# First feed-forward of a two-layer kernel: the first matmul turned round, its four transposes left out, sixteen gathers ahead, results written over the gathered rows

## The chip, the cores and the metric

The kernel runs on one core of a Trainium2 chip. The metric is the device time of one execution in microseconds (us). TensorE is called PE here, its weight loads PEld, VectorE DVE, ScalarE ACT, GpSimd POOL, SyncE SP; SPq is SP's queue of transfers.

## The reference

Two layers, each of the form x = x + attention(layernorm(x)) * silu(feedforward(layernorm(x))). T = 2048 tokens of D = 128 numbers, float32. The change touches only the feed-forward of the first layer, an expert-choice mixture:

```python
E, S, D, M, K = 48, 4, 128, 128, 32           # W1 (E,S,D,M), W2 (E,S,M,K)
cap = int(1.5 * T / E)                        # 64 tokens for each expert
vals, idx = jax.lax.top_k((xf @ Wr.T).T, cap)
w = jax.nn.softmax(vals, axis=-1)
xg = xf[idx]                                  # the gather
h = gelu(einsum('ecd,esdm->ecsm', xg, W1) + b1[:, None])   # "up"
y = einsum('ecsm,esmk->ecsk', h, W2) + b2[:, None]         # "down"
y = y.reshape(E, cap, D) * w[..., None]
out = zeros_like(xf).at[idx.reshape(-1)].add(y.reshape(-1, D))   # the scatter
```

## The kernel before

The instructions of each engine are written out by hand in one order per engine, with semaphores between them; there is no scheduler. In order of time: loads and first layernorm (to about 18 us), the first attention in 16 steps i (to 121 us), the first feed-forward (121 to 199 us), the join of the layers and the projections of the second layer, and the second attention with the second feed-forward woven in (to the end). DVE finds the 64 tokens of each expert during attention steps 0 to 10; in step `SLOT_STEP` = 12 PE turns the list of slots, and DVE makes the index columns `g_idx` and `s_idx` from it.

The feed-forward works on 24 pairs p of experts, 2 x 64 token rows a pair. `xg[:, p]` holds the gathered rows of a pair (a place of its own for each of the 24), `w1r` is a ring of 12 places for the 512 KB of W1 of a pair. A pair goes through these steps:

- POOL, L496: `gather(p)`, an indirect DMA from `xn_rows`. Six gathers go first, then one ahead of each scatter.
- PE, L698: `spread(p)`, one transpose of `xg[:, p]`; DVE, L1233: `lift(p)` copies it out as `xgT`.
- PE, L706: `up(p)`, two matmuls, one for each expert: `xgT` (64 columns) stands, the expert's W1 with 512 columns moves. The two stand in the two halves of the array's columns (column groups). Tokens are then the rows of the result. For float32 the trace has two weight loads and two matmul passes to each matmul.
- ACT, L1535: copies the result to `hb`. PE, L716: `turn_h(p)`, four transposes of `hb`. DVE, L1248: `bias_h(p)` adds b1 and writes `hg`. ACT, L1529: Gelu in place.
- PE, `down(p)`: L729, a matmul that brings b2; L733, eight matmuls with `hg` standing (128 rows x 64 columns) and W2 (32 columns) moving, again four in each column group.
- DVE, L1239: `scale_y(p)` multiplies by the softmax weight, into `y_sb[:, p % 4]`. POOL, L508: the scatter, an indirect DMA that adds to `acc_rows`; it waits for the scatter two before it.

PE's order is up(p), spread(p+1), turn_h(p-1), down(p-2); DVE's is lift(p+1), bias_h(p-1), scale_y(p-2); ACT's is copy(p), gelu(p-1). POOL's order is gather(p+6), scatter(p). SP loads W1 of pair p into the ring when up(p-12) is done, and after the last scatter it reads `acc_rows` back (L384), which everything later waits for.

Of the kernel before, what the change touches and what calls it, by code (L numbers as in the profile page):

```python
# [5 lines left out]
def build(nc, a, out):  # L6
# [3 lines left out]
    ALU = mybir.AluOpType  # L10
    ACT = mybir.ActivationFunctionType
# [3 lines left out]
    B, S, D = x_dram.shape  # L15
    P = 128
# [4 lines left out]
    NS, KY = a["L0_ffn_W2"].shape[1], a["L0_ffn_W2"].shape[3]  # L21
    CAP = int(1.5 * T / E0)
    NP = E0 // 2
    RING = 12
# [23 lines left out]
    for u in range(8):  # L48
        UNITS += [(u // 2, 1, 4 + 2 * (u % 2)), (u // 2, 1, 5 + 2 * (u % 2)), (2 * (u // 4), 2, u % 4)]
    NU = len(UNITS)  # L50
    SLOT_STEP = 12
    AHEAD = NU + 8
    FFN0 = 11
    OUT0 = FFN0 + 3 * NSORT + 1
# [15 lines left out]
    with ctx:  # L70
        def sb(name, shape, dt=fp32):
            return ctx.enter_context(nc.sbuf_tensor(name, shape, dt))
# [19 lines left out]
        ident = sb("ident", [P, P])  # L92
# [33 lines left out]
        w_col = sb("w_col", [P, NP])  # L126
# [12 lines left out]
        w1r = sb("w1r", [P, RING, 2 * NS, P])  # L139
        w2s = sb("w2s", [P, E0 * NS, KY])  # L140
        b1_in = sb("b1_in", [96, 2, P])
        b1T = sb("b1T", [P, E0 * NS])
        pairind = sb("pairind", [2, P])
        b2p = mem1[0:2, S:S + NP * D].rearrange("p (n d) -> p n d", d=D)
        xg = mem1[:, 5 * S:5 * S + NP * D].rearrange("p (n d) -> p n d", d=D)
        xgT = sb("xgT", [P, 2, P])
        hb = sb("hb", [P, 2, 512])
        hg = sb("hg", [P, 2, 512])
        y_sb = sb("y_sb", [P, 4, D])
        w1r_flat = w1r[:, :, :, :].rearrange("p a b c -> p (a b c)")  # L150
        w2s_flat = w2s[:, :, :].rearrange("p a b -> p (a b)")
        accs = w1r_flat[:, 0:NACC * T].rearrange("p (a t d) -> p a t d", a=NACC, d=D)
# [30 lines left out]
        def stack(side, g):  # L183
# [6 lines left out]
        f_sb = w2s_flat[:, T:2 * T].rearrange("p (t d) -> p t d", d=D)  # L190
        acc_sb = hb
        smallW = sb("smallW", [P, E1, 6])
        xs_in = y_sb
        xlT = sb("xlT", [P, P])
        hs = hg
        ys_sb = sb("ys_sb", [P, 2, D])
# [26 lines left out]
        pS = pb("pS", [P, 2, S])  # L223
        pT = pb("pT", [P, 2, 512])
        pM = pb("pM", [P, 512])
        pH = pb("pH", [P, 512])
# [20 lines left out]
                 "s_u s_um s_msp s_mt s_mte s_mrow s_s1 s_e1 s_sel s_pv1 s_ace s_tr1 s_rd1 s_nrm s_ve_b "  # L247
                 "s_pos s_te s_wj s_fa s_fae s_fb s_fbe s_relu s_fc s_fce s_al s_als s_gate "
                 "s_fin2 s_perm s_btr s_bte s_mscr s_ot s_ote s_pj1 s_fin1 s_vz s_vo s_smw s_lnb "
                 "s_xgt s_xge s_h s_hr s_ht s_hbias s_gelu s_y s_ysc s_accz s_sum s_sum_pool s_out").split()  # L250
        sm = {n: sem(n) for n in names}
        s_x = [sem(f"s_xin{c}") for c in range(4)]
        s_g = [sem(f"s_gat{i}") for i in range(4)]
# [1 line left out]
        s_sc = [sem(f"s_sc{i}") for i in range(2)]  # L255
# [8 lines left out]
        acc_t = acc_rows.rearrange("(a t p) d -> p a t d", p=P, a=NACC)  # L264
        w1_v = a["L0_ffn_W1"].rearrange("e s d m -> d (e s) m")
        w2_v = a["L0_ffn_W2"].rearrange("e s m k -> m (e s) k")

        def q_bank(c):

# [192 lines left out]
        def _(pool):  # L462
# [24 lines left out]
                               in_=pairind[:, :].rearrange("r (e c) -> r e c", e=2), compare_op=ALU.not_equal, fill=1.0,  # L487
# [5 lines left out]
            def gather(p):  # L493
                if p >= 4:
                    pool.wait_ge(s_g[p % 4], 16 * (p // 4))
                pool.indirect_dma_start(out=xg[:, p, :], out_offset=None, in_=xn_rows,  # L496
                                        in_offset=bass.IndirectOffsetOnAxis(ap=g_idx[:, p:p + 1], axis=0),
                                        ).then_inc(s_g[p % 4], 16)
            for p in range(6):
                gather(p)  # L500
            pool.wait_ge(sm["s_accz"], 16 * NACC)
            for p in range(NP):
                if p + 6 < NP:
                    gather(p + 6)
                pool.wait_ge(sm["s_ysc"], p + 1)
                if p >= 2:
                    pool.wait_ge(s_sc[p % 2], 16 * (p // 2))
                pool.indirect_dma_start(out=acc_rows,  # L508
                                        out_offset=bass.IndirectOffsetOnAxis(ap=s_idx[:, p:p + 1], axis=0),
                                        in_=y_sb[:, p % 4, :], in_offset=None,  # L510
                                        compute_op=ALU.add).then_inc(s_sc[p % 2], 16)

            def build_v(g):
# [37 lines left out]
            for n in range(NG * NSTEP + 2):  # L551
# [22 lines left out]
        def _(pe):  # L574
# [13 lines left out]
            for j in range(4):  # L588
                last = nc.tensor.transpose(pT[:, 0, j * P:j * P + P], w_in[:, j, :], ident[:, :])
# [6 lines left out]
            for j in range(2):  # L596
                last = nc.tensor.transpose(pM[:, 64 + 96 * j:160 + 96 * j], b1_in[:, j, :], ident[0:96, 0:96])
# [4 lines left out]
            last = nc.tensor.transpose(pM[:, 272:272 + 6 * E1], small_in[:, :], ident[0:6 * E1, 0:6 * E1])  # L602
# [97 lines left out]
            def up(p):  # L700
                pe.wait_ge(sm["s_xge"], p + 1)
                pe.wait_ge(s_w1[p % RING], 16 * (p // RING + 1))
                if p >= 2:
                    pe.wait_ge(sm["s_hr"], p - 1)
                for e in range(2):
                    last = nc.tensor.matmul(pS[64 * e:64 * e + 64, p % 2, 0:512], xgT[:, p % 2, 64 * e:64 * e + 64],  # L706
                                            w1r[:, p % RING, NS * e:NS * e + NS, :], start=True, stop=True)
                last.then_inc(sm["s_h"], 1)

            def turn_h(p):  # L710

                pe.wait_ge(sm["s_hr"], p + 1)
                if p >= 2:
                    pe.wait_ge(sm["s_hbias"], p - 1)
                for s in range(NS):
                    last = nc.tensor.transpose(pS[:, p % 2, 512 + P * s:512 + P * s + P], hb[:, p % 2, P * s:P * s + P], ident[:, :])  # L716
                last.then_inc(sm["s_ht"], 1)

            def down(p):
                pe.wait_ge(sm["s_gelu"], p + 1)  # L720
                if p == 0:
                    pe.wait_ge(sm["s_b2load"], 16)
                    pe.wait_ge(sm["s_w2load"], 64)
                    pe.wait_ge(sm["s_cc"], 4)
                    pe.wait_ge(sm["s_fin"], NT)
                if p >= 2:
                    pe.wait_ge(sm["s_ysc"], p - 1)
                yb = (pM, pH)[p % 2]
                nc.tensor.matmul(yb[:, 0:D], pairind[:, :], b2p[:, p, :], start=True, stop=False,  # L729
                                 skip_group_check=True)  # L730
                for n in range(2 * NS):
                    e, s = n // NS, n % NS
                    last = nc.tensor.matmul(yb[64 * e:64 * e + 64, KY * s:KY * s + KY],  # L733
                                            hg[:, p % 2, 64 * n:64 * n + 64], w2s[:, (2 * p + e) * NS + s, :],
                                            start=False, stop=(n == 2 * NS - 1), skip_group_check=True)
                last.then_inc(sm["s_y"], 1)

            spread(0)
            for p in range(NP):
                up(p)  # L740
                if p + 1 < NP:
                    spread(p + 1)
                if p:
                    turn_h(p - 1)
                if p >= 2:
                    down(p - 2)
            turn_h(NP - 1)
            down(NP - 2)
            down(NP - 1)

# [236 lines left out]
        def _(dve):  # L987
# [246 lines left out]

            def scale_y(p):
                dve.wait_ge(sm["s_y"], p + 1)
                if p >= 4:
                    dve.wait_ge(s_sc[p % 2], 16 * (p // 2 - 1))
                nc.vector.tensor_scalar(y_sb[:, p % 4, :], (pM, pH)[p % 2][:, 0:D], w_col[:, p:p + 1], None,  # L1239
                                        ALU.mult).then_inc(sm["s_ysc"], 1)  # L1240

            lift(0)
            def bias_h(p):
                dve.wait_ge(sm["s_ht"], p + 1)
                if p >= 2:

                    dve.wait_ge(sm["s_y"], p - 1)
                nc.vector.tensor_tensor(hg[:, p % 2, :].rearrange("p (e s c) -> p e s c", e=2, s=NS),  # L1248
                                        pS[:, p % 2, 512:1024].rearrange("p (s e c) -> p e s c", s=NS, e=2),
                                        b1T[:, 2 * NS * p:2 * NS * (p + 1)].rearrange("p (e s) -> p e s", e=2)  # L1250
                                        .unsqueeze(3).to_broadcast([P, 2, NS, 64]), ALU.add).then_inc(sm["s_hbias"], 1)

            for p in range(NP):
                if p + 1 < NP:
# [224 lines left out]
        def _(act):  # L1479
# [36 lines left out]
            for i in range(NT):  # L1516
# [6 lines left out]
                if i == CAP // 8 + 1:  # L1523
                    act.wait_ge(sm["s_wn"], 1)
                    nc.scalar.activation(slot_m[:, :], slot_v[:, :], ACT.Exp, bias=slot_s[:, 0:1],
                                         accum_out=slot_s[:, 1:2]).then_inc(sm["s_we"], 1)
            def gelu_h(p):
                act.wait_ge(sm["s_hbias"], p + 1)
                nc.scalar.activation(hg[:, p % 2, :], hg[:, p % 2, :], ACT.Gelu).then_inc(sm["s_gelu"], 1)  # L1529

            for p in range(NP):
                act.wait_ge(sm["s_h"], p + 1)
                if p >= 2:
                    act.wait_ge(sm["s_ht"], p - 1)
                nc.scalar.copy(hb[:, p % 2, :], pS[:, p % 2, 0:512]).then_inc(sm["s_hr"], 1)  # L1535
                if p:
                    gelu_h(p - 1)
            gelu_h(NP - 1)


            def silus(b):
                for c in (2 * b, 2 * b + 1):
# [169 lines left out]
```

## Time and profile before

| | us |
|---|---|
| median of 3 runs | 628.88 |
| lowest and highest run | 628.68, 635.64 |
| span of the profiled execution | 628.4 |
| PE busy | 523.0 (83%) |
| DVE busy | 402.8 (64%) |
| ACT busy | 319.0 (51%) |
| POOL busy | 165.9 (26%) |

The span is the time from the first to the last instruction of the one execution that the profiler recorded. No time of its own is given for that execution; the span is 0.3 us under the lowest run and 0.5 us under the median, and that is what lies around it. Shares are averages over stages that differ, so the stage of the change is to be read by itself.

### The profile page before, as it was taken

How to read it: one execution, taken by the hardware profiler on the slowest of the kernel's cores; microseconds unless marked ns; L12 is line 12 of the kernel's file. 1: busy time of each engine (PE TensorE's matmuls, PEld its weight loads, DVE VectorE, ACT ScalarE, POOL GpSimd, SP SyncE). 2: the span in 40 equal slices, each digit the busy share in tenths (PEclk: the TensorE clock that was granted, in tenths of full speed). 3: DMA queues.
4: the chain of work that ended last, by engine and by line, in shares of the span. 5: the costliest groups of instructions: out<-in, count | busy, mean ns of one | idle time of the engine just before them, and what ended most of it. 6: DMA issues, size and time to landing. Idle time of an engine off the chain costs nothing. (4 is left out here: it accounts for less than half of the span.)

```text
span 628.4 us, 10229 instructions
## 1 busy us (share of the span) xinstructions
PE 523.0 (83%) x3597; PEld 297.1 (47%) x3597; DVE 402.8 (64%) x840; ACT 319.0 (51%) x622; POOL 165.9 (26%) x183
## 2 busy tenths in 40 slices
PE   3988859899983064597699999999999999999893
PEld 3556648556552023173233555545555455564321
DVE  6389934244441778169867878778777787875135
ACT  2443434454431164334057576666666667666663
POOL 2000001268884424001155202112021110211663
PEclk9999979999997575755579999999999999999986
DMA  4999930199335972121101101201112011000112
GB/s 124 291 282 143 235 86 8 55 223 217 43 44 93 313 201 108 67 110 80 56 26 55 67 27 36 79 13 67 37 29 81 16 59 44 17 6 13 27 39 71
DMA packets 100424, 56.34 MB, mean 90 GB/s; under 512 B 29924, under 2 KB 95742, under 8 KB 99198
## 3 DMA queue, kind: packets, MB, share of 16 engines
q1 hardware_dynamic: 95126, 50.45, 30.7%
q0 software_dynamic: 5248, 5.25, 5.1%
q8 instruction: 29, 0.48, 0.3%
q14 instruction: 21, 0.17, 0.1%
HBM read 40.38 MB, written 15.27 MB: 89 GB/s over the span
## 5 line engine op out<-in xcount | busy, mean ns | idle before, releaser
L1638 ACT ACTIVATE qk_mem<-pT 128x512 f32<-128x512 f32 (+3 forms) x320 | 147.8, 493 | 113.4 <-PE pT L870 107.9
L1332 DVE TENSOR_REDUCE negm<-pS 128x1 f32<-128x640 f32 (+3 forms) x128 | 128.8, 1020 | 24.4 <-PE pS L848 23.0
L845 PE MATMUL pS<-w1r 72*128 72x512 bf16 (+3 forms) x384 | 109.2, 361 | 10.1 <-DMA w1r<-k_scr 6.6
L870 PE MATMUL pT<-w1r 75*128 75x512 bf16 (+3 forms) x320 | 102.4, 336 | 3.8 <-DMA w1r<-m_scr 1.9
L558 POOL TENSOR_SCALAR_AFFINE_SELECT qk_mem<-qk_mem 128x512 f32<-128x512 f32 x64 | 42.7, 667 | 220.9 <-ACT qk_mem L1638 193.8
L885 PE MATMUL pM<-qk_mem,xnT 128*32 128x512 f32 (+3 forms) x768 | 83.6, 506 | 6.0 <-ACT qk_mem L1638 2.5
L1328 DVE TENSOR_REDUCE negm<-pS 128x2 f32<-128x256 f32 (+1 forms) x64 | 52.4, 819 | 13.3 <-PE pS L848 13.2
L848 PE MATMUL pS<-causal,identb 128*128 128x128 bf16 x256 | 58.3, 237 | 0.0
L845 PEld LDWEIGHTS pS<-w1r 72*128 72x128 bf16 x384 | 38.4, 107 | 29.6 <-DMA w1r<-k_scr 7.5
L496 POOL DMA_INDIRECT mem<-xn_rows,g_idx x24 | 23.6, 984 | 108.3 <-DVE s_idx L1212 101.3
L870 PEld LDWEIGHTS pT<-w1r 75*128 75x128 bf16 x320 | 32.4, 103 | 36.6 <-ACT qk_mem L1638 23.4
L508 POOL DMA_INDIRECT acc_rows<-y_sb,s_idx x24 | 37.9, 1577 | 21.8 <-DVE y_sb L1239 15.1
L848 PEld LDWEIGHTS pS<-causal,identb 128*128 128x128 bf16 x256 | 27.0, 106 | 23.4 <-issue 7.1
L1513 ACT ACTIVATE mem<-pS,nbias 128x1024 f32<-128x1024 f32 x16 | 17.9, 1117 | 30.6 <-DVE nbias L1164 30.6
L648 PE MATMUL pS<-qk_mem 128*128 128x512 f32 x64 | 31.0, 611 | 0.9 <-DVE v_sb L1138 0.9
L706 PE MATMUL pS<-w1r,xgT 128*64 128x512 f32 x96 | 30.1, 613 | 0.9 <-DVE xgT L1233 0.9
L1629 ACT ACTIVATE qk_mem<-pS 128x1024 f32<-128x1024 f32 (+3 forms) x32 | 23.8, 785 | 13.3 <-PE pS L870 12.9
L1439 DVE TENSOR_TENSOR hg<-pH,s_tile 128x512 f32<-128x512 f32 x23 | 15.9, 692 | 22.1 <-PE pH L905 22.1
L885 PEld LDWEIGHTS pM<-qk_mem,xnT 128*32 128x32 f32 x768 | 15.9, 108 | 28.7 <-issue 17.2
L658 PE MATMUL pT<-ident,mem 128*128 128x128 f32 x128 | 18.1, 287 | 13.6 <-ACT mem L1513 13.6
L911 PEld LDWEIGHTS pH<-s_sb,hg 128*128 128x128 f32 x184 | 22.3, 191 | 14.4 <-issue 14.4
L905 PEld LDWEIGHTS pH<-xlT,s_sb 128*128 128x128 f32 x184 | 22.3, 191 | 12.9 <-issue 12.9
(278 smaller groups left out, 852.3 us busy)
## 6 DMA issues: line engine op xcount, KB each, us to landing
w1r<-in_L_ffn_W_dram SPq DMA_DIRECT2D x24, 512.0 KB, 5.2
w1r<-q_scr SPq DMA_DIRECT2D x24, 192.0 KB
w1r<-k_scr SPq DMA_DIRECT2D x24, 192.0 KB
acc_rows<-s_sb SPq DMA_DIRECT2D x4, 1024.0 KB, 10.1
w1r<-acc_rows SPq DMA_DIRECT2D x16, 256.0 KB, 5.1
w2s<-in_L_ffn_W_dram SPq DMA_DIRECT2D x4, 768.0 KB, 13.1
mem<-in_L_ffn_w_dram SPq DMA_DIRECT2D x1, 2048.0 KB, 10.0
mem<-in_L_ffn_w_dram SPq DMA_DIRECT2D x8, 256.0 KB, 6.5
```

The source lines that it names most:

```text
L508: pool.indirect_dma_start(out=acc_rows, out_offset=bass.IndirectOffsetOnAxis(ap=s_idx[:, p:p + 1], axis=0), in_=y_sb[:, p % 4, :], in_offs ...
L558: pool.affine_select(out=blk_, in_=blk_, compare_op=ALU.is_ge, fill=0.0, base=0, pattern=[[0, GH], [1, P]], channel_multiplier=-1).then_in ...
L648: last = nc.tensor.matmul(pS[:, i % 2, h * 512:h * 512 + 512], qT[:, i * P:i * P + P], kT[:, b * S + h * 512:b * S + h * 512 + 512], start ...
L706: last = nc.tensor.matmul(pS[64 * e:64 * e + 64, p % 2, 0:512], xgT[:, p % 2, 64 * e:64 * e + 64], w1r[:, p % RING, NS * e:NS * e + NS, :] ...
L845: last = nc.tensor.matmul(pS[:, u % 2, at:at + w], stack(0, g)[0:KQ, h, qt * P:qt * P + P], stack(1, g)[0:KQ, h, k0:k0 + w], start=True, s ...
L848: last = nc.tensor.matmul(pS[:, u % 2, at + w - P:at + w], identb[:, :], causal[:, :], start=False, stop=True)
L870: nc.tensor.matmul(bank, stack(1, g)[0:KM, j, kt * P:kt * P + P], stack(0, g)[0:KM, j, q0:q0 + cols], start=True, stop=True).then_inc(sm[" ...
L885: last = nc.tensor.matmul(pM[32 * j:32 * j + 32, q0 - qc * 512:q0 - qc * 512 + cols], v_ext[:, g % 2, kt, j, :], pr1[:, n % 2, j, 0:cols], ...
L1328: nc.vector.tensor_reduce(negm[:, j:j + 2, qt], pS[:, u % 2, :].rearrange("p (a k) -> p a k", a=2)[:, :, 0:keys], AX.X, ALU.max, negate=Tr ...
L1332: nc.vector.tensor_reduce(negm[:, j, qt:qt + 1], pS[:, u % 2, 0:keys], AX.X, ALU.max, negate=True).then_inc(sm["s_um"], 1)
L1629: nc.scalar.activation(pr1[:, n % 2, 2 * a:2 * a + 2, 0:cols], pS[:, a, :].rearrange("p (j q) -> p j q", j=2)[:, :, 0:cols], ACT.Exp, scal ...
L1638: nc.scalar.activation(pr1[:, n % 2, j, 0:cols], pT[:, j % 2, 0:cols], ACT.Exp, scale=SC1).then_inc(sm["s_e1"], 1)
```

## The change

`up(p)` becomes eight matmuls, one for each expert and each of its four W1 matrices: the W1 matrix (128 x 128) stands, and the 64 columns of `xgT` of its expert move. The result has M as its rows already, so the copy to `hb` (ACT) and the four transposes (PE) go. `bias_h` reads the result of `up` directly. PSUM places of the result and SBUF places of `h` are now four in turn (`h_bank`, `h_out`) instead of two. Sixteen gathers go ahead of the first scatter, the other eight one ahead of every second scatter; the slots are turned one attention step earlier. `scale_y` writes its result over `xg[:, p]`, and the scatter reads there, so `scale_y` no longer waits for a scatter. `xs_in`, which shared its place with `y_sb`, has its own.

```diff
-    SLOT_STEP = 12
+    SLOT_STEP = 11
+    AHEAD0 = 16
...
+        def h_bank(p):
+            return pS[:, p % 2, 512 * (p // 2 % 2):512 * (p // 2 % 2) + 512]
+        def h_out(p):
+            return (hg, hb)[p // 2 % 2][:, p % 2, :]
...
-            for p in range(6):
+            for p in range(AHEAD0):
                 gather(p)
             pool.wait_ge(sm["s_accz"], 16 * NACC)
             for p in range(NP):
-                if p + 6 < NP:
-                    gather(p + 6)
+                if p % 2 and AHEAD0 + p // 2 < NP:
+                    gather(AHEAD0 + p // 2)
                 pool.wait_ge(sm["s_ysc"], p + 1)
...
-                                        in_=y_sb[:, p % 4, :], in_offset=None,
+                                        in_=xg[:, p, :], in_offset=None,
...
             def up(p):
                 pe.wait_ge(sm["s_xge"], p + 1)
                 pe.wait_ge(s_w1[p % RING], 16 * (p // RING + 1))
-                if p >= 2:
-                    pe.wait_ge(sm["s_hr"], p - 1)
-                for e in range(2):
-                    last = nc.tensor.matmul(pS[64 * e:64 * e + 64, p % 2, 0:512], xgT[:, p % 2, 64 * e:64 * e + 64],
-                                            w1r[:, p % RING, NS * e:NS * e + NS, :], start=True, stop=True)
+                if p >= 4:
+                    pe.wait_ge(sm["s_hbias"], p - 3)
+                for n in range(2 * NS):
+                    e = n // NS
+                    last = nc.tensor.matmul(h_bank(p)[:, 64 * n:64 * n + 64], w1r[:, p % RING, n, :],
+                                            xgT[:, p % 2, 64 * e:64 * e + 64], start=True, stop=True)
...
-            def turn_h(p):
-                pe.wait_ge(sm["s_hr"], p + 1)
-                if p >= 2:
-                    pe.wait_ge(sm["s_hbias"], p - 1)
-                for s in range(NS):
-                    last = nc.tensor.transpose(pS[:, p % 2, 512 + P * s:512 + P * s + P], hb[:, p % 2, P * s:P * s + P], ident[:, :])
...
             def scale_y(p):
                 dve.wait_ge(sm["s_y"], p + 1)
-                if p >= 4:
-                    dve.wait_ge(s_sc[p % 2], 16 * (p // 2 - 1))
-                nc.vector.tensor_scalar(y_sb[:, p % 4, :], (pM, pH)[p % 2][:, 0:D], w_col[:, p:p + 1], None,
+                nc.vector.tensor_scalar(xg[:, p, :], (pM, pH)[p % 2][:, 0:D], w_col[:, p:p + 1], None,
...
             def bias_h(p):
-                dve.wait_ge(sm["s_ht"], p + 1)
-                if p >= 2:
-                    dve.wait_ge(sm["s_y"], p - 1)
+                dve.wait_ge(sm["s_h"], p + 1)
+                if p >= 4:
+                    dve.wait_ge(sm["s_y"], p - 3)
...
             for p in range(NP):
-                act.wait_ge(sm["s_h"], p + 1)
-                if p >= 2:
-                    act.wait_ge(sm["s_ht"], p - 1)
-                nc.scalar.copy(hb[:, p % 2, :], pS[:, p % 2, 0:512]).then_inc(sm["s_hr"], 1)
-                if p:
-                    gelu_h(p - 1)
-            gelu_h(NP - 1)
+                act.wait_ge(sm["s_hbias"], p + 1)
+                nc.scalar.activation(h_out(p), h_out(p), ACT.Gelu).then_inc(sm["s_gelu"], 1)
```

## Rows read from the trace of the kernel before

**Rows 1.** Busy time by engine in two stretches, granted PE clock, DMA share, GB/s

```profile
121.00:196.00 75.00, 69.79 (x652) 42.20 (x650) 32.29 (x73) 31.66 (x50) 53.68 (x41) 1.00 0.59 121
196.00:206.00 10.00, 0.00 (x0) 0.00 (x0) 0.54 (x1) 0.00 (x0) 0.98 (x1) 0.50 0.68 171
```

**Rows 2.** Timeline of PE, one pair; start, length (us), line, shapes, count

```profile
162.11 0.74 PE L733 MATMUL pM<-w2s,hg 128*64 128x32 f32 x13
162.63 0.64 PE L706 MATMUL pS<-w1r,xgT 128*64 128x512 f32 x1
...
163.84 0.33 PE L698 MATMUL pT<-ident,mem 128*128 128x128 f32 x1
164.01 0.60 PE L716 MATMUL pS<-ident,hb 128*128 128x128 f32 x4
164.54 0.48 PE L729 MATMUL pH<-mem,pairind 2*128 2x128 f32 x2
164.95 0.56 PE L733 MATMUL pH<-w2s,hg 128*64 128x32 f32 x8
```

**Rows 3.** Timeline of PE, end of the attention and the first two pairs

```profile
119.10 2.05 PE L671 MATMUL pH<-v_sb,mem 128*128 128x128 f32 x16 [0.72 <-ACT mem L1522]
120.99 0.27 PE L698 MATMUL pT<-ident,mem 128*128 128x128 f32 x1
121.79 1.08 PE L706 MATMUL pS<-w1r,xgT 128*64 128x512 f32 x4 [0.53 <-DVE xgT L1233]
122.80 0.33 PE L698 MATMUL pT<-ident,mem 128*128 128x128 f32 x1
123.51 1.08 PE L706 MATMUL pS<-w1r,xgT 128*64 128x512 f32 x4 [0.38 <-DVE xgT L1233]
```

**Rows 4.** L805, 8 columns moving: timeline, durations (ns), and that stretch's clock

```profile
271.82 0.98 PEld L805 LDWEIGHTS pT<-cenT,xnT 128*128 128x128 f32 x4 [0.17 <-issue]
```
```profile
L805 PEld LDWEIGHTS pT<-cenT,xnT x32: 333/333/338, 271.8 to 283.9; 128*128 128x128 f32 x32
```
```profile
260.00:280.00 20.00, 17.80 (x71) 12.49 (x71) 11.26 (x12) 6.88 (x9) 0.00 (x0) 0.51 0.23 84
```

**Rows 5.** Timeline of PE, PEld and DVE at the end of the stage

```profile
189.47 0.48 PE L729 MATMUL pH<-mem,pairind 2*128 2x128 f32 x2
189.88 0.80 PEld L733 LDWEIGHTS pH<-w2s,hg 128*64 128x64 f32 x16
...
190.72 0.42 PEld L716 LDWEIGHTS pS<-ident,hb 128*128 128x128 f32 x4
...
190.83 0.35 DVE L1239 TENSOR_SCALAR y_sb<-pH,w_col 128x128 f32<-128x128 f32 x1 [0.56 <-PE pH L733]
...
192.68 0.35 DVE L1239 TENSOR_SCALAR y_sb<-pM,w_col 128x128 f32<-128x128 f32 x1 [0.57 <-PE pM L733]
...
192.83 0.48 PE L729 MATMUL pH<-mem,pairind 2*128 2x128 f32 x2 [0.19 <-ACT hg L1529]
...
194.19 0.35 DVE L1239 TENSOR_SCALAR y_sb<-pH,w_col 128x128 f32<-128x128 f32 x1 [1.16 <-PE pH L733]
```

**Rows 6.** Timeline: POOL's gather and scatters, the stalled spread, SP's first read-back

```profile
182.05 0.99 POOL L496 DMA_INDIRECT mem<-xn_rows,g_idx  x1 [0.31 <-issue]
...
193.31 1.55 POOL L508 DMA_INDIRECT acc_rows<-y_sb,s_idx  x1 [0.30 <-DVE y_sb L1239]
195.43 1.55 POOL L508 DMA_INDIRECT acc_rows<-y_sb,s_idx  x1 [0.57 <-issue]
```
```profile
183.21 0.33 PE L698 MATMUL pT<-ident,mem 128*128 128x128 f32 x1 [1.98 <-DMA mem<-xn_rows,g_idx]
```
```profile
198.76 0.37 SPq L384 DMA_DIRECT2D w1r<-acc_rows  x1
```

**Rows 7.** Timeline: the weights of the slots, and PE's value matmuls of step 10

```profile
92.68 0.28 DVE L1200 TENSOR_SCALAR slots<-slot_m,slot_s 48x128 f32<-48x128 f32 x1
...
98.37 1.95 PE L671 MATMUL pM<-v_sb,mem 128*128 128x128 f32 x16
```

More of the change, by code:

```diff
@@ L148, in build @@
         hg = sb("hg", [P, 2, 512])
-        y_sb = sb("y_sb", [P, 4, D])
+        xs_in = sb("xs_in", [P, 4, D])
         w1r_flat = w1r[:, :, :, :].rearrange("p a b c -> p (a b c)")
@@ L192, in build @@
         smallW = sb("smallW", [P, E1, 6])
-        xs_in = y_sb
         xlT = sb("xlT", [P, P])
@@ L249, in build @@
                  "s_fin2 s_perm s_btr s_bte s_mscr s_ot s_ote s_pj1 s_fin1 s_vz s_vo s_smw s_lnb "
-                 "s_xgt s_xge s_h s_hr s_ht s_hbias s_gelu s_y s_ysc s_accz s_sum s_sum_pool s_out").split()
+                 "s_xgt s_xge s_h s_hbias s_gelu s_y s_ysc s_accz s_sum s_sum_pool s_out").split()
         sm = {n: sem(n) for n in names}
@@ L702, in up @@
                 pe.wait_ge(s_w1[p % RING], 16 * (p // RING + 1))
-                if p >= 2:
-                    pe.wait_ge(sm["s_hr"], p - 1)
-                for e in range(2):
-                    last = nc.tensor.matmul(pS[64 * e:64 * e + 64, p % 2, 0:512], xgT[:, p % 2, 64 * e:64 * e + 64],
-                                            w1r[:, p % RING, NS * e:NS * e + NS, :], start=True, stop=True)
-                last.then_inc(sm["s_h"], 1)
-            def turn_h(p):
-                pe.wait_ge(sm["s_hr"], p + 1)
-                if p >= 2:
-                    pe.wait_ge(sm["s_hbias"], p - 1)
-                for s in range(NS):
-                    last = nc.tensor.transpose(pS[:, p % 2, 512 + P * s:512 + P * s + P], hb[:, p % 2, P * s:P * s + P], ident[:, :])
-                last.then_inc(sm["s_ht"], 1)
+                if p >= 4:
[4 more added lines that the diff above has]
+                                            xgT[:, p % 2, 64 * e:64 * e + 64], start=True, stop=True)
+                last.then_inc(sm["s_h"], 1)
             def down(p):
@@ L733, in down @@
                     last = nc.tensor.matmul(yb[64 * e:64 * e + 64, KY * s:KY * s + KY],
-                                            hg[:, p % 2, 64 * n:64 * n + 64], w2s[:, (2 * p + e) * NS + s, :],
+                                            h_out(p)[:, 64 * n:64 * n + 64], w2s[:, (2 * p + e) * NS + s, :],
                                             start=False, stop=(n == 2 * NS - 1), skip_group_check=True)
@@ L742, in _ @@
                     spread(p + 1)
-                if p:
-                    turn_h(p - 1)
                 if p >= 2:
                     down(p - 2)
-            turn_h(NP - 1)
             down(NP - 2)
@@ L1243, in bias_h @@
             def bias_h(p):
-                dve.wait_ge(sm["s_ht"], p + 1)
-                if p >= 2:
-                    dve.wait_ge(sm["s_y"], p - 1)
[L1248 to L1251, printed above, removed]
+                dve.wait_ge(sm["s_h"], p + 1)
+                if p >= 4:
+                    dve.wait_ge(sm["s_y"], p - 3)
+                nc.vector.tensor_tensor(h_out(p).rearrange("p (n c) -> p n c", n=2 * NS),
+                                        h_bank(p).rearrange("p (n c) -> p n c", n=2 * NS),
+                                        b1T[:, 2 * NS * p:2 * NS * (p + 1)].unsqueeze(2).to_broadcast([P, 2 * NS, 64]),
+                                        ALU.add).then_inc(sm["s_hbias"], 1)
             for p in range(NP):
@@ L1526, in _ @@
                                          accum_out=slot_s[:, 1:2]).then_inc(sm["s_we"], 1)
-            def gelu_h(p):
+            for p in range(NP):
                 act.wait_ge(sm["s_hbias"], p + 1)
-                nc.scalar.activation(hg[:, p % 2, :], hg[:, p % 2, :], ACT.Gelu).then_inc(sm["s_gelu"], 1)
-            for p in range(NP):
-                act.wait_ge(sm["s_h"], p + 1)
-                if p >= 2:
-                    act.wait_ge(sm["s_ht"], p - 1)
-                nc.scalar.copy(hb[:, p % 2, :], pS[:, p % 2, 0:512]).then_inc(sm["s_hr"], 1)
-                if p:
-                    gelu_h(p - 1)
-            gelu_h(NP - 1)
+                nc.scalar.activation(h_out(p), h_out(p), ACT.Gelu).then_inc(sm["s_gelu"], 1)
             def silus(b):
```

## The prediction

> **What bounds the kernel now.** I read three views in this order: the busy time of each engine by stretch, the timeline of PE inside one pair, and the timeline of all engines at the end of the stage. The first shows that from 121 to 196 us PE is busy 69.79 of 75 us at the full clock, 2.4 GHz (granted 1.00), with POOL next at 53.68 [rows 1]. The second shows why: the pairs follow each other with no idle time on PE. From the first L733 matmul of one pair to that of the next is 162.11 to 164.95, so **2.84 us a pair** [rows 2]. Its parts: down until the next up 0.52 (162.11 to 162.63), up until spread 1.21, spread 0.17, the four transposes 0.53, the b2 matmul 0.41 (together 2.84) [rows 2]. DVE (32.29) and ACT (31.66) are each busy under half of the stretch [rows 1]. POOL needs 0.99 + 0.31 for a gather and 1.55 + 0.30 for a scatter, 3.15 us a pair while both are issued, more than PE's 2.84; so gathers fall behind, and PE has one visible stall of 1.98 us for them [rows 6]. The third view is what the stage hands on: last scale_y 194.19, last scatter 195.43, first read-back 198.76, and everything later hangs on that [rows 5, 6]. The sum below is therefore one date: when does that read-back go out after the change.
>
> **The new up, the term that decides.** It removes four transposes (0.53 us a pair) and puts 16 weight loads of 128 x 128 with 16 passes of 64 columns in the place of 4 loads of 64 columns with 4 passes of 512. The trace has the same standing tile in float32 twice. L671 loads 128 x 128 for every pass of 128 columns: from its first of 16 to the next matmul behind them it takes 119.10 to 120.99, 1.89 us, that is 17 times 0.111 (16 and one load that nothing hides) [rows 3]. Is 0.111 the load or the stream of 128 columns? L805 tells: only 8 columns move there, and still four loads take (0.98 - 0.333) / 3 = 0.216 us each, at a granted clock of 0.51, the 1.2 GHz level [rows 4]; at the full clock that is 0.108. So the load sets the pace, and halving the columns that move saves next to nothing. Bounds: 17 x 0.108 = 1.84 and 1.89; I take **1.86 us**, 0.109 a load. The old up took 1.21 while it also drained.
>
> **The overlap that goes.** Old up stands in column groups, as down does, so its first group starts while down's second group is still running: 0.52 after down's start [rows 2]. A standing tile of 128 columns needs both groups to be done. The row for that is at the end of the stage, where the transposes follow down directly: 189.88 to 190.72, 0.84 us [rows 5]. I take 0.84; the other end is 0.52.
>
> **The rest of a pair.** b2 until down's eight: 0.41 [rows 2]. Spread until b2: the last of the four transposes starts 0.33 after the first (they are 0.11 apart), and b2 is 0.53 after the first [rows 2], so 0.20. New pair: 0.41 + 0.84 + 1.86 + 0.20 = **3.31 us**, against 2.84. The transposes give back 0.53, the old up's 1.21 goes too, but 1.86, the lost 0.32 and 0.03 at spread take more.
>
> **What lies beside PE.** ACT loses 24 copies, DVE nothing; both were under PE and stay so. From spread's matmul to the next up is 0.71 (122.80 to 123.51) [rows 3], well under the 1.45 of down in between. Bias and Gelu of pair p-1 have a whole pair's time. The removed waits (scale_y on a scatter, up on the ACT copy) were not the last to end. The two waits added (up and bias_h on the pair four earlier) are long met; nothing is queued behind them. POOL: a pair now costs 1.85 + 0.65 = 2.50 while gathers remain, under 3.31, so it waits for PE, and the stalls for gathers go. SP's W1 loads depend on up(p-12) and get more time. Sixteen gathers at 1.30 are 21 us, spent beside the attention, on a POOL that is idle there. Turning the slots one step earlier: they are complete at 92.96, and PE reaches the place at about 100.3 (98.37 + 1.95) [rows 7], so I cost it at nothing; were they late, DVE would hold the row maximum and with it each attention step behind it, and a wait of a few us would be added in full.
>
> **The date.** up(0) starts at 121.79 as before. Three ups with 0.71 between them: 121.79 + 3 x 1.86 + 2 x 0.71 = 128.79; then 0.20 + 0.41 + 0.84 to up(3) at 130.24; 20 pairs of 3.31 to up(23) at 196.44. b2 of pair 21 follows 1.86 - 0.11 + 0.20 later, 198.39. Then the chain of the last pairs, from the rows: b2 to scale_y 1.36 (189.47 to 190.83), scale_y to the last b2 2.00 (190.83 to 192.83), of which 0.2 is a wait for the last transposes, so 1.80, and again 1.36 (192.83 to 194.19) [rows 5]: last scale_y at **202.91**, before 194.19. PE alone would be ready earlier (198.39 + 2 x 1.25 = 200.89 for the last b2, against 201.55), so this chain counts. The last scatter starts 0.63 after its scale_y (192.68 to 193.31) and not 1.24 (194.19 to 195.43), as at this pace the scatter two before is done; the read-back follows 3.33 later (195.43 to 198.76) [rows 5, 6]. 202.91 + 0.63 + 3.33 = 206.87, that is **8.1 us later** than 198.76. In terms: 20 pairs x 0.47 = +9.4; the first three ups, 1.01 each before (121.79 to 122.80 [rows 3]), 3 x 0.85 = +2.6; the last scatter -0.6; what remains, -3.3, is PE's stalls for gathers, of which one alone is 1.98 [rows 6], and the Gelu table, which ACT then loads before its first wait. The span goes from 628.4 to 636.5. The profiled span lies 0.5 under the median, so the median goes to **637.0**. About 2% (12.6 us) is what a measurement of this kernel can tell from no change; this is 1.3%.
>
> **A rule weighed.** L671 starts a load-and-pass every 0.111 us, and a pass of 128 columns alone takes about as long as its load, so loads run beside passes here [rows 3]. The Trainium skill (TensorE: Matmul & The Clock Gate, section The mechanism) says that a weight load overlaps a running matmul only when its row group differs. By that rule load and pass would add; the trace disagrees with it. It is the slower rival below. For the lost overlap the Trainium skill (TensorEngine Tiling, section Key Properties) says that a change of tiling mode drains TensorE; the 0.84 agrees, and it speaks against the second rival.
>
> **The rivals.** How the stage answers to the time s of one load and pass: 24 ups with 17 s each, so 407 s in all; at s = 0.109 it is +8.1, and it breaks even at s = 0.109 - 8.1 / 407 = 0.09.
> - Short passes let loads go faster. For it: half the columns move. Against: L805 with 8 columns [rows 4]. At s = 0.08 it is 407 x 0.029 = 11.8 less: -3.7, **625**. At s = 0.055, half of L671's, PE would need 2.39 a pair, and POOL decides: first scatter at about 128.2, then 23 x 1.85 + 8 x 1.30 = 53, and up to 2 more as scatters behind each other run 2.12 apart [rows 6], so the last at about 183, read-back 186.3, -12.4: **616**.
> - The 128-column load starts while down's second group runs: 0.52 instead of 0.84, 21 times, 6.7 less: **630**. Against it [rows 5].
> - Loads and passes don't overlap at short passes: s = 0.108 + 0.055 = 0.163, 407 x 0.054 = 22 more: +30, **659**. It decides as soon as s is over 0.12 (then 4.5 more, past 641.5). Against: L671.
> - The granted clock falls inside the stage, as now only behind it, where PE is idle for 10 us (0.50) [rows 1]. Less of each pair would be streaming. At 1.2 GHz a load takes 0.216 [rows 4], the 24 pairs take about twice their 79 us: some **700** if for all of it. Against: PE never stops in the new order, and the loads and passes of L671 run at the full clock.
>
> **How the numbers follow.** Forecast 0.70, itself 632 to 643: each row is exact to some 0.03 us and is taken 24 times, and the stages behind run in part at the lower clock [rows 1, 4] and may meet it at other places once they start later; one of the three runs was 7 us longer than the others (635.64). Faster loads 0.08 (625) and 0.02 (616), kept overlap 0.10 (630), added loads 0.05, clock 0.05. The range 627 to 644 leaves out 616, 659, 700, half of the cases around 625 and the far ends of the forecast, 2 in 10. Faster by over 2% (under 616.3): 0.04. Slower by over 2% (over 641.5): 0.10 from the two slow rivals and 0.07 from the forecast's upper end, 0.17. Within 2%: 0.79.
>
> **What would show it.** In the new timeline: L706's 16 passes 0.11 apart; up until spread 1.86; L733 until up 0.84; pairs 3.31 apart; PE without stalls for gathers; POOL idle for DVE in each pair; last scale_y near 203; read-back near 207; the stages behind unchanged in length. It is wrong if the passes are 0.06 to 0.09 apart, if the clock in the stage is under 1.00, or if a wait of up on DVE or on W1's DMA shows.

## The result and the profile after

| | us |
|---|---|
| predicted | 637.0 (627 to 644) |
| changed kernel, median of 4 runs | 701.25 (699.78 to 703.32) |
| kernel before, median of the runs beside it | 630.71 (628.68 to 635.64) |
| ratio to before | 1.1096, 95% interval 1.1024 to 1.1168 |
| span of the profiled execution | 699.3 |

Executions of one kernel lie up to about 10 us apart, the longer ones at a lower mean clock; the ratios here leave out those more than 1.5% above the fastest of their kernel, so a ratio is not the quotient of two medians.

The change costs 11%, not 1.3%. The measured time is that of the rival to which the prediction gave a chance of 0.05: the clock of PE falls inside the stage.

Two rows of the page, 40 slices of 17.5 us, tell it at once: PE is as busy as it can be, and in the stage its clock is half of what it was.

```profile
PE   4988688999999991335976999999999999999884
PEclk9999989555555555566555899999999999999986
```

Busy time by stretch of the changed kernel (columns as in [rows 1]). The attention still runs at the full clock (1.00, the 2.4 GHz level), then the stage at 0.50, the 1.2 GHz level:

```profile
94.00:121.00 27.00, 25.55 (x177) 20.83 (x176) 10.21 (x29) 13.35 (x23) 14.03 (x15) 1.00 0.13 34
...
125.00:265.00 140.00, 139.62 (x824) 127.58 (x823) 29.12 (x70) 16.39 (x25) 44.14 (x31) 0.50 0.29 60
```

PE is busy 139.62 of 140 us there; the missing 0.38 is the gap ahead of up(2), and behind it PE waits for nobody. A busy share near 100% is no sign of speed. The timeline of PE shows the place (start, length, line, shapes, count, idle time before):

```profile
119.48 2.05 PE L679 MATMUL pH<-v_sb,mem 128*128 128x128 f32 x16 [0.73 <-ACT mem L1517]
121.37 0.27 PE L706 MATMUL pT<-ident,mem 128*128 128x128 f32 x1
122.18 2.00 PE L715 MATMUL pS<-xgT,w1r 128*128 128x64 f32 x16 [0.53 <-DVE xgT L1230]
124.01 0.28 PE L706 MATMUL pT<-ident,mem 128*128 128x128 f32 x1
124.68 3.60 PE L715 MATMUL pS<-xgT,w1r 128*128 128x64 f32 x16 [0.38 <-DVE xgT L1230]
128.07 0.42 PE L706 MATMUL pT<-ident,mem 128*128 128x128 f32 x1
128.87 3.68 PE L715 MATMUL pS<-xgT,w1r 128*128 128x64 f32 x16 [0.38 <-DVE xgT L1230]
```

up(0) is as forecast: 122.18 to the next spread 1.83 us (forecast 1.86). up(1) has the same instructions and takes 3.39 (124.68 to 128.07). The clock has halved between the two, and it doesn't come back. One pair much later:

```profile
182.75 3.68 PE L715 MATMUL pS<-xgT,w1r 128*128 128x64 f32 x16
186.22 0.42 PE L706 MATMUL pT<-ident,mem 128*128 128x128 f32 x1
186.57 0.79 PE L729 MATMUL pH<-mem,pairind 2*128 2x128 f32 x2
187.30 1.51 PE L733 MATMUL pH<-w2s,hg 128*64 128x32 f32 x16
188.74 3.68 PE L715 MATMUL pS<-xgT,w1r 128*128 128x64 f32 x16
```

A pair is 5.99 us (182.75 to 188.74), before 2.84 [rows 2]. The last scale_y, the last scatter and the first read-back, which answer to [rows 5, 6]:

```profile
264.81 0.35 DVE L1234 TENSOR_SCALAR mem<-pH,w_col 128x128 f32<-128x128 f32 x1 [1.81 <-PE pH L733]
```
```profile
265.44 1.55 POOL L516 DMA_INDIRECT acc_rows<-mem,s_idx  x1 [0.62 <-DVE mem L1234]
```
```profile
268.81 6.80 SPq L392 DMA_DIRECT2D w1r<-acc_rows  x10
```

The read-back goes out at 268.8, before at 198.8: 70.1 later. The span grew by 70.9, so nearly all of it is in this stage. No pair waits for a gather, and POOL waits for DVE, as forecast.

### The profile page after: what moved, and what is told of

It reads as the page before. It is cut to its first block and busy times, and to the rows that moved or that the text cites. A ratio compares the mean times of both kernels' runs of the same rounds, so it can differ in the third digit from the quotient of the medians.

```text
span 699.3 us, 10523 instructions
## 1 busy us (share of the span) xinstructions
PE 598.1 (86%) x3789; PEld 385.7 (55%) x3789; DVE 400.3 (57%) x840; ACT 304.9 (44%) x598; POOL 165.4 (24%) x183
## 5 line engine op out<-in xcount | busy, mean ns | idle before, releaser
L715 PE MATMUL pS<-xgT,w1r 128*128 128x64 f32 x384 | 86.5, 418 | 1.3 <-DVE xgT L1230 1.3
L715 PEld LDWEIGHTS pS<-xgT,w1r 128*128 128x128 f32 x384 | 82.0, 324 | 3.4 <-DVE xgT L1230 2.0
L516 POOL DMA_INDIRECT acc_rows<-mem,s_idx x24 | 37.6, 1565 | 96.3 <-DVE mem L1234 96.3
L1230 DVE COPY xgT<-pT 128x128 f32<-128x128 f32 x24 | 7.0, 291 | 78.8 <-PE pT L706 78.8
L1524 ACT ACTIVATE hg<-hg 128x512 f32<-128x512 f32 x12 | 7.6, 629 | 65.9 <-DVE hg L1243 65.9
L1524 ACT ACTIVATE hb<-hb 128x512 f32<-128x512 f32 x12 | 7.6, 629 | 60.3 <-DVE hb L1243 60.3
```

The lines of the kernel that those rows point to most:

```text
L516: pool.indirect_dma_start(out=acc_rows, out_offset=bass.IndirectOffsetOnAxis(ap=s_idx[:, p:p + 1], axis=0), in_=xg[:, p, :], in_offset=Non ...
L715: last = nc.tensor.matmul(h_bank(p)[:, 64 * n:64 * n + 64], w1r[:, p % RING, n, :], xgT[:, p % 2, 64 * e:64 * e + 64], start=True, stop=True)
```

## The experiments

The time was missed by the clock, so each experiment asks what makes it fall, what holds it down, or what a part of the change is worth without it. Three theories at first. **A**: the passes stream too few columns behind each load, so the clock can't stay up in this stage at all. **B**: the clock falls from an event at the start, the idle gaps of PE (0.53, 0.38, 0.38 us) between the first ups, and then stays down. **C**: it is another part, the sixteen gathers or the earlier slots. Each result is a median, with the ratio to the kernel before run beside it. Most experiments have two executions and one trace, so beside the trace stands the mean granted clock of the whole execution, which is known for each: 0.795 to 0.806 in the four of the changed kernel, 0.879 to 0.898 in those of the kernel before that ran beside the experiments.

### The two halves of the change

**e1_gathers_only**: the kernel before with `AHEAD0 = 16`, `SLOT_STEP = 11` and the results over `xg`; up, transposes and copies as before.

```diff
-            for p in range(6):
+            for p in range(AHEAD0):
                 gather(p)
...
-                                        in_=y_sb[:, p % 4, :], in_offset=None,
+                                        in_=xg[:, p, :], in_offset=None,
```

> The kernel before with only the gathers, the slots one step earlier and the results over the gathered rows. Theory A (the clock falls because up's passes of 64 columns behind loads of 128 columns leave the array streaming too little of the time) and theory B (it falls because of the idle gaps between the first three, now longer, ups, and stays down once fallen) both expect a granted clock of 1.00 in the stage, pairs 2.84 apart, no stalls for gathers (-2.7) and the last scatter sooner (-0.6): 625 us. Theory C (the sixteen gathers or the earlier slots do it) expects the clock at 0.50 in the stage and 690 or more.

Measured: 629.79 (10 runs), ratio 0.9983 (0.9938 to 1.0027): no change. The clock stayed up, so C is out. PE's part came as priced: from the first spread to the first matmul behind the last down it was 73.1 us before (120.99 [rows 3] to 194.08 in the timeline), and now it is 70.4 (122.59 to 192.96).

Of these 2.7 us nothing reached the end of the stage (first read-back 199.23, before 198.76), for two reasons. The attention ended 1.6 later in this execution (122.59 against 120.99), and POOL's last scatter waited 2.20 us for the scatter two before it, where the prediction had taken 0.63 after the last scale_y:

```profile
192.19 1.55 POOL L508 DMA_INDIRECT acc_rows<-mem,s_idx  x1 [0.31 <-DVE mem L1237]
195.94 1.55 POOL L508 DMA_INDIRECT acc_rows<-mem,s_idx  x1 [2.20 <-DMA acc_rows<-mem,s_idx]
```

**e2_up_only**: the new up, bias and Gelu; gathers and `y_sb` as before.

> The new up without transposes, but six gathers ahead and the results in the four places as before. A and B: clock 0.50 from about 125 us, pairs 5.99 apart, about 701 us. C: clock 1.00, pairs 3.31 apart, about 637 us.

Measured: 699.61 (2 runs, mean clock 0.807 and 0.803), ratio 1.1123 (1.1038 to 1.1207); granted clock 0.50 from 127 to 260 us. The loss belongs to the new up alone. But the clock falls one pair later than in the changed kernel: up(1) is still fast behind its gap, up(2) is slow.

```profile
122.04 2.00 PE L715 MATMUL pS<-xgT,w1r 128*128 128x64 f32 x16 [0.53 <-DVE xgT L1230]
...
124.54 2.00 PE L715 MATMUL pS<-xgT,w1r 128*128 128x64 f32 x16 [0.39 <-DVE xgT L1230]
...
127.04 3.47 PE L715 MATMUL pS<-xgT,w1r 128*128 128x64 f32 x16 [0.39 <-DVE xgT L1230]
```

### More columns behind the same loads

**e3_wide**: seven of the eight matmuls of up move their 64 columns twice; the second copy falls on the place of the next matmul and is overwritten by it. More work for PE, the same loads, the same gaps.

```diff
-                    last = nc.tensor.matmul(h_bank(p)[:, 64 * n:64 * n + 64], w1r[:, p % RING, n, :],
-                                            xgT[:, p % 2, 64 * e:64 * e + 64], start=True, stop=True)
+                    if n < 2 * NS - 1 and True:
+                        last = nc.tensor.matmul(h_bank(p)[:, 64 * n:64 * n + 128].rearrange("p (r c) -> p r c", r=2), w1r[:, p % RING, n, :],
+                                                xgT[:, p % 2, 64 * e:64 * e + 64].unsqueeze(1).to_broadcast([P, 2, 64]), start=True, stop=True)
+                    else:
...
```

> The changed kernel, but seven of the eight matmuls of up move their 64 columns twice over (128 columns, the second copy is overwritten by the next matmul), as many loads as before. A: the array streams twice as long behind each load, the load still sets the pace at the full clock (0.111 us as L671), clock 1.00 in the stage, pairs 3.3 apart, about 637 us. B and C: clock 0.50 from about 125 us as before, about 701 us.

Measured: 637.85 (4 runs, mean clock 0.880 to 0.897), ratio 1.0178 (1.0065 to 1.0291). Nearly twice the columns, 63 us less. Clock 1.00 to the end of the stage with the same gaps:

```profile
121.70 1.83 PE L716 MATMUL pS<-xgT,w1r 128*128 128x128 f32 x14 [0.53 <-DVE xgT L1234]
123.36 0.33 PE L719 MATMUL pS<-xgT,w1r 128*128 128x64 f32 x2
123.53 0.28 PE L706 MATMUL pT<-ident,mem 128*128 128x128 f32 x1
124.19 1.83 PE L716 MATMUL pS<-xgT,w1r 128*128 128x128 f32 x14 [0.38 <-DVE xgT L1234]
```

Here up until spread is 1.83 with 128 columns, in the changed kernel 1.83 with 64: the load sets the pace, as the prediction said. B as it stood (the gaps alone) is out: the gaps are there and the clock stays. A was right in this run, and wrong in the next.

**e4_wide_first_half**: the same, in pairs 0 to 11 only (`if n < 2 * NS - 1 and p < 12`).

> The columns doubled in pairs 0 to 11 only. A: clock 1.00 until about pair 12 (some 165 us), then 0.50: eleven or twelve pairs of 5.99 in place of 3.31, 637 + 30 = about 667 us. B: if it was a start event that the doubled columns avoid, the clock stays at 1.00 to the end, about 637 us; if they don't avoid it, 701 us. C: 701 us.

Measured: 640.59 (2 runs, mean clock 0.880 and 0.897), ratio 1.0184 (1.0029 to 1.0339), not 667. From 165 us all passes of up have 64 columns, and the clock stays at 1.00:

```profile
165.00:200.00 35.00, 35.00 (x384) 32.01 (x383) 13.76 (x33) 7.08 (x12) 19.15 (x14) 1.00 0.27 28
```

```profile
165.88 2.00 PE L719 MATMUL pS<-xgT,w1r 128*128 128x64 f32 x16
167.71 0.28 PE L706 MATMUL pT<-ident,mem 128*128 128x128 f32 x1
167.92 0.48 PE L733 MATMUL pM<-mem,pairind 2*128 2x128 f32 x2
168.33 0.91 PE L737 MATMUL pM<-w2s,hg 128*64 128x32 f32 x16
169.18 2.00 PE L719 MATMUL pS<-xgT,w1r 128*128 128x64 f32 x16
```

The changed kernel's own pair, at the full clock, is **3.30 us** (165.88 to 169.18); forecast 3.31. The same instructions in the same order run on and on at 1.00 here and at 0.50 in the changed kernel. Thin passes don't pull the clock down by themselves; A falls too.

### What the start must have

Here a thin up is one whose passes move 64 columns, a wide one moves 128. Two theories were left: thin passes **and** gaps together, or three thin ups with no down between them, idle or not.

**e6_wide_first3**: twice the columns in pairs 0 to 2 only (`p < 3`).

> The changed kernel with the columns of up moved twice over in pairs 0 to 2 only. Both theories that put the fall into the first three ups: clock 1.00 in the whole stage, pairs 3.30 apart, about 637 us. A theory in which it takes twelve wide pairs to hold the clock: a fall somewhere after 130 us and 645 to 700 us.

Measured: 638.33 (10 runs), ratio 1.0110 (1.0069 to 1.0151); clock 1.00 from 121 to 200 us. Three of 24 pairs decide the whole stage.

**e5_two_ahead**: all passes thin, but spread and lift two pairs ahead, so that the ups follow each other without a gap.

```diff
             spread(0)
+            spread(1)
             for p in range(NP):
                 up(p)
-                if p + 1 < NP:
-                    spread(p + 1)
+                if p + 2 < NP:
+                    spread(p + 2)
...
             lift(0)
+            lift(1)
...
-                if p + 1 < NP:
-                    lift(p + 1)
+                if p + 2 < NP:
+                    lift(p + 2)
```

> The changed kernel with spread and lift of a pair two ahead in place of one, so that the first three ups follow each other with no idle time on PE; all passes of up still 64 columns. Gaps theory (the clock falls at the start of the stage because PE idles between the first three ups): clock 1.00 in the stage, 2 x 0.7 saved, about 636 us. Thin-stream theory (it falls because three ups of load-bound 64-column passes follow each other with no down between them, idle or not): clock 0.50 from about 125 us, about 700 us.

Measured: 641.77 (2 runs, mean clock 0.877 and 0.889), ratio 1.0125 (1.0011 to 1.0238). The idle time between the ups is gone, and with it the fall; 0.42 ahead of up(0) is left and does nothing:

```profile
122.98 2.00 PE L715 MATMUL pS<-xgT,w1r 128*128 128x64 f32 x16 [0.42 <-DVE xgT L1231]
124.81 0.28 PE L706 MATMUL pT<-ident,mem 128*128 128x128 f32 x1
124.93 1.90 PE L715 MATMUL pS<-xgT,w1r 128*128 128x64 f32 x16
126.66 0.28 PE L706 MATMUL pT<-ident,mem 128*128 128x128 f32 x1
126.78 1.90 PE L715 MATMUL pS<-xgT,w1r 128*128 128x64 f32 x16
```

Its 641.77 is 5 over the expected 636. The stage isn't to blame, its read-back goes out at 207.21; what differs behind it is described at the end.

**e11_gaps_filled**: the changed kernel with three matmuls of 512 bfloat16 columns ahead of up(1) and up(2). Nothing reads their result. One wait is added ahead of up(0), for an event of the attention; the gap there is 0.58 us with it, 0.53 without.

```diff
             spread(0)
+            pe.wait_ge(sm["s_k1"], 10)
             for p in range(NP):
+                for _ in range(3 if p in (1, 2) else 0):
+                    nc.tensor.matmul(pS[:, 1, 512:1024], identb[:, :], onesb[:, :].unsqueeze(1).to_broadcast([P, 4, P]), start=True, stop=True)
                 up(p)
```

> The changed kernel with three matmuls of 512 bfloat16 columns (0.64 us together) ahead of up(1) and of up(2), where PE otherwise idles. If it is the idle time with nothing streaming that lets the clock fall: 1.00 in the stage, about 638 us. If only the order of the passes matters: 0.50, about 701 us.

Measured: 637.64 (2 runs, mean clock 0.897 and 0.894), ratio 1.0105 (1.0037 to 1.0173). Six matmuls more, 64 us less; clock 1.00 from 121 to 200 us.

```profile
122.42 1.97 PE L715 MATMUL pS<-xgT,w1r 128*128 128x64 f32 x16 [0.58 <-issue]
...
124.35 0.81 PE L742 MATMUL pS<-onesb,identb 128*128 128x512 bf16 x3
124.99 1.90 PE L715 MATMUL pS<-xgT,w1r 128*128 128x64 f32 x16
```

The order of ups and downs is that of the changed kernel, so the order alone isn't the cause. The fills both end the idle time and stream columns; that ending the idle time is enough is what e5 shows.

**e10_gaps_mid**: the counter-test. e5, with two such gaps put into the middle of the stage, where downs run between the ups.

```diff
             spread(0)
+            spread(1)
             for p in range(NP):
+                if p in (12, 13):
+                    pe.wait_ge(sm["s_ysc"], p - 2)
                 up(p)
...
```

> e5 (clock 1.00 in the whole stage) with two idle gaps of PE of about 0.7 us put in ahead of up(12) and up(13), by a wait for the scaled result of the pair just computed. If gaps of that size are enough to let the clock fall while the passes are thin, it falls at about 162 us and stays: 641 + 11 x 2.7 = about 670 us. If a fall needs the start's order (three ups with no down between) as well, the clock stays at 1.00: 641 + 1.4 = about 643 us.

Measured: 668.33 (2 runs, mean clock 0.843 and 0.848), ratio 1.0591 (1.0519 to 1.0664); the gap theory had said about 670.

```profile
157.64 0.91 PE L733 MATMUL pH<-w2s,hg 128*64 128x32 f32 x16
159.00 2.00 PE L715 MATMUL pS<-xgT,w1r 128*128 128x64 f32 x16 [0.44 <-DVE mem L1237]
...
161.46 1.45 PE L733 MATMUL pM<-w2s,hb 128*64 128x32 f32 x16
163.35 3.68 PE L715 MATMUL pS<-xgT,w1r 128*128 128x64 f32 x16 [0.44 <-DVE mem L1237]
```

The first gap, 0.44 us, was enough here: up(12) behind it is still fast, the down that follows is slow (1.45 for 0.91), and the second gap comes only then. From there on the clock stays at 0.50:

```profile
161.00:240.00 79.00, 72.34 (x440) 65.74 (x439) 15.56 (x37) 9.46 (x14) 24.86 (x17) 0.50 0.17 23
```

What isn't settled is when a gap bites. In e2 the clock fell at up(2), in the changed kernel and in e7 at up(1), with the same gaps. And near the end of the stage PE waits 0.45 us for ACT ahead of the last b2 matmul, behind thin ups, in e5, e6 and e11 alike. The last down behind it takes 1.42 us in e5 (the clock falls in it), in e6 and e11 it takes 0.91, at the full clock:

```profile
200.83 0.48 PE L733 MATMUL pH<-mem,pairind 2*128 2x128 f32 x2 [0.45 <-ACT hb L1528]
201.24 0.91 PE L737 MATMUL pH<-w2s,hb 128*64 128x32 f32 x16
```

(These two rows are of e6.) So such a gap can bring the fall at once (changed kernel), 2.5 us later (e10, 159.00 to 161.46) or not before the stage ends (e6, e11); what decides was not tried.

### What brings it back

**e7_wide_from3**: the reverse of e6, pairs 0 to 2 thin, twice the columns from pair 3 on (`p >= 3`).

> The reverse: pairs 0 to 2 as in the changed kernel, the columns doubled from pair 3 on. All expect the fall at about 125 us. If what is streamed holds the clock down afterwards, the doubled columns bring it back to 1.00 within some 7 to 20 us, each pair until then 2.7 us longer: 642 to 650 us. If the clock stays where it fell until PE has idled or something else changes: about 700 us.

Measured: 646.63 (2 runs, mean clock 0.883 and 0.882), ratio 1.0201 (1.0090 to 1.0313). The clock fell as in the changed kernel and was back after one wide up:

```profile
134.94 3.36 PE L716 MATMUL pS<-xgT,w1r 128*128 128x128 f32 x14
...
138.76 0.59 PE L733 MATMUL pH<-mem,pairind 2*128 2x128 f32 x2
139.28 0.91 PE L737 MATMUL pH<-w2s,hg 128*64 128x32 f32 x16
```

So it is what the passes stream that holds the clock down in the changed kernel: thin passes, back to back, keep PE 100% busy and leave it at 0.50 for 140 us; wide ones brought it back within 5 us (from 134.94 to 139.28).

### Fills behind the stage

The same cure was tried where PE is idle behind the stage (195 to 262 us), on e1. **e8_filled**: 110 and 32 matmuls of 512 bfloat16 columns in the two long waits there.

```diff
+            pe.wait_ge(sm["s_k1"], 10)
+            for _ in range(110):
+                nc.tensor.matmul(pS[:, 1, 0:512], identb[:, :], onesb[:, :].unsqueeze(1).to_broadcast([P, 4, P]), start=True, stop=True)
             pe.wait_ge(sm["s_bte"], 2)
...
```

> The kernel before with the gathers part of the change (as e1), and PE's two idle stretches behind the stage filled with matmuls of 512 bfloat16 columns whose result nothing reads (110 and 32 of them, 0.21 us each at the full clock). If streaming holds the clock, it stays at 1.00 from 195 us through the idle 25 us, the projections up to 255 us take half their time and the next recovery comes sooner: 3 to 15 us under e1, 612 to 625 us. If the clock falls all the same, the fill takes twice as long and delays the projections: 640 us or more.

Measured: 630.19 (10 runs), ratio 0.9937 (0.9892 to 0.9982). That is between the two branches of the expectation (612 to 625, or 640 and more) and no gain on e1 (629.79): the clock fell again between and behind the fills (0.88 from 191 to 250 us, 0.76 from 250 to 262, 0.50 from 262 to 330).

**e9_filled_more**: five fills (112, 8, 8, 44, 45), and e5's spread two ahead, on e1.

> The kernel before with the gathers part of the change, spread and lift two ahead (1.4 us less at the start of the stage), and five fills of 512-column matmuls in PE's idle stretches from 191 to about 262 us (112, 8, 8, 44 and 45 of them). If streaming holds the clock through the waits, the granted clock is 1.00 to about 285 us and the stretch from 195 to 330 us gets 8 to 20 us shorter than before: 605 to 620 us. If the clock falls again behind the last fill and returns as late as in e8 (338 us there), only some 5 us are gained: 620 to 628 us.

Measured: 628.44 (12 runs, 621.07 to 630.85), before beside it 631.36; ratio 0.9917 (0.9875 to 0.9959). That is 0.8% under the kernel before, clear of 1 but well within the 2% that the prediction gives as what can be told from no change. No run reached the 605 to 620 of a clock that holds; the other branch (620 to 628, the clock falls behind the last fill) is what came, just above its upper end. In the traces the first read-back already goes out 2.0 earlier (196.72, before 198.76), ahead of most of what the fills could change; what they bring by themselves isn't shown. Two stretches of this kernel:

```profile
190.00:262.00 72.00, 66.25 (x296) 30.28 (x294) 38.98 (x113) 25.21 (x36) 21.17 (x9) 0.98 0.60 169
262.00:330.00 68.00, 55.36 (x249) 27.19 (x248) 49.39 (x96) 24.76 (x50) 17.93 (x21) 0.53 0.18 67
```

The fill does hold the clock (0.98 from 190 to 262), but there the waits for ACT, DVE and DMA set the time; behind the last fill short waits of PE for DVE come between thin work again, and the clock is 0.53 (before, in the same stretch, 0.56) where PE's speed would count. It also comes back later: from 330 to 335 us it is still 0.50 here, while in the kernel before it is 0.80 from 320 to 325 and 1.00 from there.

## Why the prediction was wrong

- **The step that failed** is the weighing of the last rival: "Against: PE never stops in the new order, and the loads and passes of L671 run at the full clock". The first half is false, and the prediction's own rows say so: its date has 0.71 between the ups, twice, and of each 0.38 is idle. The second half is true and doesn't carry over: L671 moves 128 columns behind each load [rows 3], the new up 64. e3 differs from the changed kernel in those columns alone, and its clock stays at 1.00; in the changed kernel it is 0.50 from 125 to 265 us, which is the 64 us between 637 and 701.
- **The price of that rival** came out nearly right (some 700, measured 701.25), but not by its working: 24 pairs at "about twice their 79 us" would be 79 more than 637, so 716. A pair takes 5.99 in place of 3.30 at half the clock, 1.8 times: up until spread grows from 1.83 to 3.47, the other parts from 1.47 to 2.52.
- **The missing mechanism** is the pair of conditions. In the kernel before, the same gaps (0.53, 0.38) stood between passes of 512 columns [rows 3] and did nothing, nor did the stall of 1.98 [rows 6]: the clock is 1.00 from 121 to 196 us [rows 1]. The change removed columns from behind the loads, and made gaps matter that hadn't mattered. Removing either one, the gaps (e5, e11) or the thin passes in three pairs (e3, e6), gives 638 to 642; putting a gap back (e10) gives 668.
- **New up 1.86**: 1.83 at the full clock, and 1.73 where it follows another matmul of 128 standing columns without a gap (124.93 to 126.66 in e5). **Pair 3.31**: 3.30. **Read-back 206.9**: 207.0 to 207.9 in e3, e4, e5, e6 and e11. **Time 637.0**: e3 637.85, e6 638.33, e11 637.64. The sum was that of this change with the clock held, in part by luck: two terms at the end missed and nearly cancel. From the first spread to the last scale_y the forecast has 81.9 (120.99 to 202.91), e3, e6 and e11 take 81.4.
- **The load sets the pace**: shown by e3. **The lost overlap, 0.84**: 168.33 to 169.18 in e4, 0.85. The two rivals with faster loads and the one with kept overlap are out.
- **Loads and passes that add** are out as well. In e3 14 loads with passes of 128 columns and two with 64 take the same 1.83 us as 16 with 64 in the changed kernel. A line of the Trainium skill (TensorE: Matmul & The Clock Gate, section The mechanism) has loads overlap running matmuls only in other row groups; the same section also lets a load for the background weight buffer go ahead. The trace disagrees with the first; whether these loads are of the second kind, no run shows.
- **What remains, -3.3 (stalls for gathers and the Gelu table)**: PE's part of the stage is 2.7 shorter in e1 (70.4 for 73.1). **Last scatter -0.6**: wrong at the pace for which it was forecast. It starts 1.6 after the last scale_y in e3, e6 and e11 (1.65, 1.63, 1.57), not 0.63: the last three scale_y of e11 come at 199.99, 201.24 and 203.01, faster than POOL can send their scatters (200.61, 202.47, 204.58); in e1, at 2.84, it is 2.87 (193.07 to 195.94). The 0.63 came only in the changed kernel, at 5.99 a pair.
- **Slots one step earlier at nothing**: the first gather of e1 began at 103.93. The first spread starts at 120.47 to 122.59 in the traces with the earlier slots, at 120.99 and 121.24 in the two without (the kernel before, e2), and e1 as a whole is no slower; no price was seen beyond how far these dates vary anyway.
- A rule that would have helped stands in the Trainium skill (TensorE: Matmul & The Clock Gate, section A second HAM failure mode: psum-queue depth-cycling): in another kernel, small idle times of PE between groups of matmuls let the clock go up and down. The trace agrees that idle times under 1 us can do it. It differs in what follows: in the changed kernel the clock didn't go up again for 140 us. And in the kernel before, with 512 columns a pass, the gaps left it at 1.00.

## What to carry to other kernels

What these runs teach: when an edit trades moving columns for weight loads, ask what PE's clock will do, and not only what PE's busy share will: look for every idle gap of PE in the new order, however short, and compare the columns behind each load with a stretch known to hold the full clock. Where a stage starts with a dependency chain (spread, lift, up), run that chain one step further ahead (e5) or put some wide matmuls into the gaps (e11); six of them were worth 64 us here. Neither made this change pay: with the clock held it is still 1% to 2% slower than the kernel before, as a pair takes 3.30 for 2.84. And where one step of a forecast can be wrong by ten times all others together, its chance deserves the closest look at the rows.

## What the runs showed of the hardware that was not expected

- One instruction stream, two steady speeds: pairs of 3.30 us at a granted clock of 1.00 (e4 from 165 us, e5, e6, e11) and of 5.99 at 0.50 (the changed kernel, e2, e10 from 161 us). Which one it is was decided by idle gaps of 0.38 to 0.53 us between thin passes; in e10 one of 0.44 was enough.
- Twice the columns cost nothing at the full clock (1.83 for 1.83 us). The load sets the pace, and a pass of 128 float32 columns takes about as long as the load: four passes of 512 take 1.92 us in e9 (222.40 to 224.32), so 0.12 for 128 columns, as an estimate, beside 0.108 for the load.
- The end of the lower clock behind the stage differs among executions that are nearly alike up to there, by about 18 us. In e3 and e11 the clock is 1.00 from about 329 us (spans 634.6 and 635.2), in e4, e5 and e6 from about 347 (642.1 to 642.7), with read-backs of 207.0 to 207.9 in all five. That makes it the likely place of e5's 5 us over its expectation. Stretch 329 to 348 us of e3, then of e5:

```profile
329.00:348.00 19.00, 17.93 (x135) 7.60 (x136) 14.22 (x21) 13.41 (x28) 12.50 (x14) 1.00 0.12 42
```
```profile
329.00:348.00 19.00, 18.53 (x86) 7.35 (x85) 8.59 (x11) 7.83 (x18) 12.30 (x14) 0.50 0.13 42
```

What decides between the two was not tried.
